# Second attention with row-group scores and V between rotations, and identity products in TensorE's pauses

**Profile.** The page is one execution under the profiler, slowest core; times in us unless marked ns, Lnnn a source line. Parts: engine busy times, 40 slices in busy tenths (PEclk is TensorE's granted clock), DMA queues, the critical chain, the costliest instruction groups (busy, mean ns, idle before and its releaser), DMA issues.

```text
span 931.0 us, 14966 instructions
## 1 busy us (share of the span) xinstructions
PE 773.6 (83%) x5997; PEld 673.1 (72%) x5997; DVE 495.1 (53%) x950; ACT 371.6 (40%) x724; POOL 341.9 (37%) x299
## 2 busy tenths in 40 slices
PE   4875586977889999999957789877999999998547
PEld 3543265654689999999945478657999999996434
DVE  0254458976463333343366464447465665644774
ACT  0121229723235655555410455533444444422220
POOL 0520010896154444444115554445343344401440
PEclk9885788998979999999979999978999999998757
DMA  9400040000004242221050000000423113000000
GB/s 374 161 0 1 1 180 1 0 1 1 0 1 181 75 193 92 91 92 46 1 203 0 1 2 1 1 1 1 168 72 134 68 69 108 30 1 1 3 3 24
DMA packets 11701, 55.43 MB, mean 60 GB/s; under 512 B 2451, under 2 KB 3429, under 8 KB 7537
## 3 DMA queue, kind: packets, MB, share of 16 engines
q1 hardware_dynamic: 11632, 54.49, 15.6%
HBM read 53.90 MB, written 0.58 MB: 59 GB/s over the span
## 4 chain that ended last, share of the span: by engine, by line
PE 62%; DVE 18%; POOL 8%; ACT 5%; issue 3%; DMA 2%; SPq 1%; ACTq 0%; DVEq 0%; POOLq 0%
PE PS L447 59%; POOL bc L1031 4%; POOL bc L1030 2%; DVE bc L1755 2%; DMA ring<-ws_dram 1%; PE PS L457 1%; DMA bc<-w_tok_dram 1%; DVE xn L1474 1%; POOL bc L1061 1%; DVE st L1428 1%; DVE xn L1444 1%; DVE xT L1478 1%; PE PS L632 1%; POOL rstd L986 1%; DVE bc L1771 1%
## 5 line engine op out<-in xcount | busy, mean ns | idle before, releaser
L447 PE MATMUL PS<-bc_r 128*128 128x272 f32 x1568 | 313.8, 292 | 11.4 <-DVE w_in L1840 6.2
L447 PEld LDWEIGHTS PS<-bc_r 128*128 128x128 f32 x1568 | 255.4, 192 | 14.3 <-POOL ring_r L1078 5.8
L447 PE MATMUL PS<-bc_r,ring_r 128*128 128x272 f32 x784 | 227.4, 292 | 0.0
L447 PE MATMUL PS<-bc 32*32 32x68 f32 (+11 forms) x1686 | 139.1, 322 | 49.8 <-DVE bc L1933 14.6
L447 PEld LDWEIGHTS PS<-bc 17*32 17x32 f32 (+8 forms) x1686 | 95.8, 147 | 84.6 <-DVE bc L1933 16.3
L447 PEld LDWEIGHTS PS<-bc_r,ring_r 128*128 128x128 f32 x784 | 150.5, 192 | 0.0
L1041 POOL TENSOR_TENSOR ring_r<-ring,bc_r 128x512 fp32r<-128x512 f32 x64 | 85.7, 1343 | 109.4 <-ACT bc_r L1256 108.4
L1078 POOL TENSOR_TENSOR ring_r<-ring,bc_r 128x768 fp32r<-128x768 f32 x44 | 83.4, 1899 | 109.6 <-ACT bc_r L1351 108.4
L1717 DVE TENSOR_TENSOR bc_r<-w_in,bc_r 128x544 fp32r<-128x544 f32 x64 | 51.2, 801 | 123.4 <-ACT bc_r L1278 123.2
L447 PE MATMUL PS<-ring_r,bc_r 128*128 128x272 f32 x512 | 100.8, 292 | 0.8 <-issue 0.6
L986 POOL TENSOR_TENSOR rstd<-var,cst 119x3 f32<-119x3 f32 (+1 forms) x18 | 15.0, 850 | 216.2 <-DVE var L1435 216.2
(11 more groups left out here) (258 smaller groups left out, 1042.4 us busy)
## 6 DMA issues: line engine op xcount, KB each, us to landing
ring<-ws_dram SPq DMA_DIRECT2D x11, 1536.0 KB, 6.6
ring<-ws_dram SPq DMA_DIRECT2D x16, 1024.0 KB, 4.8
bc<-w_cat_dram SPq DMA_DIRECT2D x1, 3080.0 KB, 16.8
bc<-weight_row SPq DMA_DIRECT2D x8, 272.0 KB, 5.4
bc<-w_o_dram SPq DMA_DIRECT2D x2, 1024.0 KB, 14.0
ring<-w_all_dram SPq DMA_DIRECT2D x8, 256.0 KB, 5.1
bc<-patches_dram SPq DMA_DIRECT2D x1, 1632.0 KB
w_in<-w_in_dram SPq DMA_DIRECT2D x1, 1024.0 KB, 6.0
```

Of the source, the lines that this page charges most:

```text
L447: return nc.tensor.matmul(dst, lhsT, rhs, start=start, stop=stop)
```

**Old kernel.**

| what | us |
|---|---|
| median of three runs | 930.22 |
| the profiled execution, its own time | 932.87 |
| its span in the trace | 931.0 |
| TensorE busy, products | 773.6 (83%) |
| VectorE / ScalarE / GpSimd busy | 495.1 / 371.6 / 341.9 |
| mean granted TensorE clock | 0.907 |
| TensorE waits for normalized tiles (VectorE's L1444), ten times | 21.5 |
| TensorE waits for VectorE's L1540 and L1594 (first layer) | 10.2 and 10.1 |
| TensorE waits for VectorE's L1474 (expert sums), six times | 4.3 |
| TensorE waits for VectorE's L1712 (router weights), once | 2.3 |

**Reference program.**

```python
h = (x - mu) * rsqrt(var + 1e-5) * ln_scale + ln_bias   # x is itself a layernorm of the stream
c_q = h @ w_down_q.T; c_kv = h @ w_down_kv.T             # 256 -> 128
q = rope(heads(c_q @ w_up_q.T)); k = rope(heads(c_kv @ w_up_k.T))
v = heads(c_kv @ w_up_v.T)                               # 128 -> 16 x 64
attn = softmax(q @ k.T / 8)                              # 17 x 17 for each image and head
out = (attn @ v) @ w_out.T + residual
```

**Patch.**

- Scores: no masked copy of q. Four products of 32 rows each, one for each row group, write four banks. One set of score banks in place of three, one bank for the V product's result in place of two, heads in their natural order. The order of ScalarE's steps in a unit is turned round.
- Rotations: 16 half steps over three pairs of banks in place of 8 steps over two sets of four. The ten products for V stand between them, in two banks of their own.
- Normalization: the two layernorms in a row share one set of statistics, and the second one's output is written first, from h.
- The zeroing of the last attention's buffers is cut into four and moved from chunk 6 to chunks 20, 24, 28 and 32 of the second expert layer.
- In the first expert layer the router's weights are transposed at chunks 6 and 7 (were 4 and 5), and both halves of the accumulators are read before either is added. The second layer's spread of router weights comes one load later.
- `keep_busy`: TensorE multiplies the identity by itself into a bank that nobody reads. It stands at ten places in the diff: ahead of seven transposing stages of normalizations (8, 12 or 14 products), at two waits in the first layer (40 and 38) and at one in the last attention (10).

```diff
+        SPARE = {"n0": (7, 8), "n0f": (7, 14), "n1f": (7, 14), "n2b": (7, 14), "n2f": (5, 14), "n3": (7, 14), "n3f": (6, 12)}
...
+            def keep_busy(bank, n):
+
+                for _ in range(n):
+                    mm(PS[:, bank, 0:128], ident, ident)
+
             def norm_T(L):
 
+                if L in SPARE:
+                    keep_busy(*SPARE[L])
...
+                keep_busy(7, 40)
                 pe.wait_ge(sem("f0_sel"), 1)
...
+                keep_busy(7, 38)
                 pe.wait_ge(sem("f0_av"), 1)
...
+                def values2(n):
+
+                    i, g = n // 2, n % 2
+                    if n >= 2:
+                        pe.wait_ge(sem("a2_v_sb"), n - 1)
+                    mm(PS[:N[i], 6 + g, :], cT[:, 1, T0[i]:T0[i] + N[i]], w_uv[:, 512 * g:512 * g + 512])\
+                        .then_inc(sem("a2_v"), 1)
+
+                for n in range(16):
+                    u, s = n // 2, n % 2
                     j, pp = u // 4, u % 4
-                    b = 4 * (u % 2)
-                    if u >= 2:
-                        pe.wait_ge(sem("a2_r"), u - 1)
+                    if n >= 3:
+                        pe.wait_ge(sem("a2_r"), n - 2)
                     for eo in range(2):
-                        for s in range(2):
-                            last = mm(PS[:, b + 2 * eo + s, 0:HALF], (w_uq, w_uk)[j][:, 2 * pp + eo, :],
-                                      half(cT[:, j, :], s))
+                        last = mm(PS[:, 2 * (n % 3) + eo, 0:HALF], (w_uq, w_uk)[j][:, 2 * pp + eo, :], half(cT[:, j, :], s))
                     last.then_inc(sem("a2_eo"), 1)
...
+                    if 4 <= n < 4 + 2 * TILES:
+                        values2(n - 4)
                 pe.wait_ge(sem("a2_v_sb"), 2 * TILES)
+                pe.wait_ge(sem("a2_r"), 16)
                 pe.wait_ge(sem("a2_qk_sb"), 16)
...
-                    if u >= 3:
-                        pe.wait_ge(sem("u_sm"), u - 2)
-
-                    pe.wait_ge(sem("a2_qm"), u + 1)
-                    for m in range(4):
-                        for eo in range(2):
-                            last = mm(PS[:N[i], (0, 1, 6)[u % 3], ROWS * m:ROWS * m + N[i]],
-                                      qm2[:, 8 * (u % 2) + 2 * m + eo, 0:N[i]], k2[:, 2 * m + eo, r], eo == 0, eo == 1)
+                    if u >= 1:
+                        pe.wait_ge(sem("u_sm"), u)
+                    for eo in range(2):
+                        for b in range(4):
+                            w = slice(32 * b, 32 * b + 32)
+                            last = mm(PS[:N[i], b, 0:N[i]], q2[w, 2 * g + eo, r], k2[w, 2 * g + eo, r], eo == 0, eo == 1)
                     last.then_inc(sem("u_s"), 1)
...
+                keep_busy(3, 10)
                 pe.wait_ge(sem("a3_r"), 1)
...
-                    if q == 6 and stop >= 7:
-                        nc.gpsimd.memset(zero3[0], 0.0).then_inc(sem("a3_zero"), 1)
...
+                    if q in ZEROED and stop >= 7:
+                        z = ZEROED.index(q)
+                        nc.gpsimd.memset(zero3[0][:, ZERO * z:ZERO * (z + 1)], 0.0).then_inc(sem("a3_zero"), 1)
...
+                for w, to in ((1, yn), (0, dst)) if L == "n2" else ((0, dst),):
+                    for i in range(TILES):
+                        if i in (0, EARLY):
+                            dve.wait_ge(sem("norm_rstd"), 2 * MEASURED.index(L) + (1 if i == 0 else 2))
+                        V.tensor_scalar(to[:N[i], i, :], src[:N[i], i, :], mv[:N[i], i, 0:1], rstd[:N[i], w, i:i + 1],
+                                        ALU.subtract, ALU.mult).then_inc(sem("norm_xn"), 1)
```

More of the change, by code:

```diff
@@ L24 @@
 EARLY = 3
+LN_EPS = 1e-5
 ROWS = GROUP * SEQ
@@ L136, in build @@
         mv = sb("mv", [TILES, 2])
-        var = sb("var", [TILES])
-        rstd = sb("rstd", [TILES])
+        var = sb("var", [2, TILES])
+        rstd = sb("rstd", [2, TILES])
         w_in = sb("w_in", [KD, 8 * 128])
@@ L272, in build @@
         zero3, _ = carve(BC, A3, [(2 * KD * BATCH * SLOT + QUADS * 192 + 2 * H3 * SLOT,)])
+        ZEROED = (20, 24, 28, 32)
+        ZERO = zero3[0].shape[1] // len(ZEROED)
         (kx3, sm3, p3, pt3, ac3, sq3, aT3), end = carve(
@@ L304, in as_f32, with nth_bn @@
             return ap.bitcast(F32)
-        NORMS = ["n0", "n0f", "n1", "n1f", "n2", "n2b", "n2f", "n3", "n3f"]
+        NORMS = ["n0", "n0f", "n1", "n1f", "n2b", "n2", "n2f", "n3", "n3f"]
         FED = [x for x in NORMS if x != "n2"]
+        SPARE = {"n0": (7, 8), "n0f": (7, 14), "n1f": (7, 14), "n2b": (7, 14), "n2f": (5, 14), "n3": (7, 14), "n3f": (6, 12)}
+        MEASURED = [x for x in NORMS if x != "n2b"]
         def nth(L, i=0):
             return TILES * NORMS.index(L) + i + 1
+        def nth_bn(L, i=0):
+            return TILES * MEASURED.index(L) + i + 1
         def nth_T(L, i=0):
@@ L712, in up1 @@
                                           k == 0 and a == b, k == KD - 1 and a == LO)
-                    if C == 4:
+                    if C == 6:
                         pe.wait_ge(sem("moe_rw"), 1)
                         last = weight_row(E1, range(4), (0, 0, 1, 1))
-                    if C == 5:
+                    if C == 7:
                         last = weight_row(E1, [4], [2])
@@ L789, in probs2 @@
                     for hh in range(4):
-                        last = nc.tensor.transpose(PS[:N[i], 2 + u % 2, 128 * hh:128 * hh + N[i]],
+                        last = nc.tensor.transpose(PS[:N[i], 4 + u % 2, 128 * hh:128 * hh + N[i]],
                                                    p2[:N[i], u % 4, ROWS * hh:ROWS * hh + N[i]], ident[:N[i], :N[i]])
@@ L797, in mix2 @@
                     pe.wait_ge(sem("u_pt"), u + 1)
-                    if u >= 2:
-                        pe.wait_ge(sem("a2_ot"), u - 1)
+                    if u >= 1:
+                        pe.wait_ge(sem("a2_ot"), u)
                     for hh in range(4):
                         q = DH2 * (hh % 2)
-                        last = mm(PS[q:q + DH2, 4 + u % 2, 128 * (hh // 2):128 * (hh // 2) + N[i]],
+                        last = mm(PS[q:q + DH2, 6, 128 * (hh // 2):128 * (hh // 2) + N[i]],
                                   v2[:N[i], i, DH2 * (4 * g + hh):DH2 * (4 * g + hh + 1)],
@@ L875, in _ @@
                 pe.wait_ge(sem("ld_a3"), 128)
-                pe.wait_ge(sem("a3_zero"), 1)
+                pe.wait_ge(sem("a3_zero"), len(ZEROED))
                 for i in range(QUADS):
@@ L984, in rstd_of @@
                 for z, (a, b) in enumerate(((0, EARLY), (EARLY, TILES))):
-                    pool.wait_ge(sem("norm_var"), 2 * NORMS.index(L) + z + 1)
-                    nc.gpsimd.tensor_tensor(rstd[:ROWS, a:b], var[:ROWS, a:b], bc(const("mhalf")[:ROWS, :], [ROWS, b - a]),
+                    pool.wait_ge(sem("norm_var"), 2 * MEASURED.index(L) + z + 1)
+                    w = 2 if L == "n2" else 1
+                    nc.gpsimd.tensor_tensor(rstd[:ROWS, 0:w, a:b], var[:ROWS, 0:w, a:b],
+                                            bc(const("mhalf")[:ROWS, :].unsqueeze(1), [ROWS, w, b - a]),
                                             ALU.pow).then_inc(sem("norm_rstd"), 1)
@@ L1042, in _ @@
                                             ALU.subtract).then_inc(sem("w_lo"), 1)
-                for L in ("n2", "n2b"):
-                    rstd_of(L)
+                rstd_of("n2")
             if stop >= 5:
@@ L1047, in _ @@
                     j, pp = u // 4, u % 4
-                    pool.wait_ge(sem("a2_r"), u + 1)
+                    pool.wait_ge(sem("a2_r"), 2 * (u + 1))
                     dst = (q2, k2)[j]
@@ L1332, in ot2_copy @@
                     A(oT2[:, c:c + 2, 0:N[i]],
-                      PS[:, 4 + u % 2, 0:256].rearrange("p (a b) -> p a b", a=2)[:, :, 0:N[i]], ACT.Copy).then_inc(sem("a2_ot"), 1)
+                      PS[:, 6, 0:256].rearrange("p (a b) -> p a b", a=2)[:, :, 0:N[i]], ACT.Copy).then_inc(sem("a2_ot"), 1)
                 for u in range(units + 4):
+                    if 4 <= u:
+                        ot2_copy(u - 4)
+                    if 3 <= u <= units + 2:
+                        pt2_copy(u - 3)
                     if u < units:
                         exp2(u)
[L1338 to L1343, removed]
             if stop >= 6:
@@ L1434, in norm_stats @@
                         a, b = (0, EARLY) if i - 1 == EARLY else (EARLY, TILES)
-                        V.tensor_scalar(var[:ROWS, a:b], mv[:ROWS, a:b, 1], 1e-5, None, ALU.add).then_inc(sem("norm_var"), 1)
+                        ins = V.tensor_scalar(var[:ROWS, 0, a:b], mv[:ROWS, a:b, 1], LN_EPS, None, ALU.add)
+                        if L == "n2":
+                            ins = V.tensor_scalar(var[:ROWS, 1, a:b], mv[:ROWS, a:b, 1], 1.0 + LN_EPS, LN_EPS * LN_EPS,
+                                                  ALU.mult, ALU.add)
+                        ins.then_inc(sem("norm_var"), 1)
             def norm(L, src, dst, ready=None):
```

(50 more changed lines are left out.)

40 lines of the change are left out of this document (8 added, 32 removed).

**Predicted.** TensorE was taken to set the time, except in pauses between layers and the second attention, where VectorE and ScalarE hand work back. Terms of 5, 4.5, 17, 5, 4 and 12 sum to 47.5 us: 930.2 to about 883, range 866 to 904.

**After the run.** Faster: a run takes 5.7% less time than it did.

The changed kernel takes 877.66 us (median of four runs, 876.2 to 880.22), against 930.42 us for the kernel before (four runs): a ratio of 0.9434, 95% interval 0.941 to 0.9458. On the chip of the last experiments it took 876.05 us against 933.53 us, a ratio of 0.9404 (0.9376 to 0.9433).

The account below looks back on a forecast made before the run.

Parts of the forecast that it names:

- V and rotations: Second attention, before the scores: 8.86 us of V products spread between rotations, GpSimd's last rotation still exposed; 5 us credited.
- Shared statistics: Normalizations before the second attention: V's normalization goes straight from h, dropping the second round at 479.14; 4.5 us.
- Scores: Second attention's twenty units: 32-row products replace masked ones, VectorE sets about 3.3 us a unit instead of 4.4; 17 us.
- How much cheaper a row group is: Second attention's scores: four 32-row products side by side take half or less of the masked products' 31.1 us.
- The memset: Second expert layer: L1458's 4.36 us read as collision with the 5.7 us memset; splitting and moving it frees 5 us.
- Accumulators and router: First expert layer: earlier releases of the accumulators and the later router row give 4 us more.
- The clock: Behind pauses: full speed gives 4 us each near 80 and 620 us, perhaps 20 over all; 12 us credited.
- the place near 620 us: Window at 620 us: clock 0.56 with TensorE 8.73 us busy; full speed would give back 4 us.
- the step that the products fit their pauses and hold the clock: Identity products should fit pauses of 3 to 10 us but may not hold the clock everywhere; 12 us credited.
- The way to the other side: Attention: small-product waits halve the clock, identity products overrun their pauses, time ends near 940 us; chance of slower 0.03.

Follow-up runs that it names:

- the last experiments: Changed kernel run again, 876.05 us; with identity products also ahead of the first scores and in the starting units, 871.54 us; with expert sums in the old order, 883.60 us.
- five profiles of kernels with the products: Changed kernel with masked scores, 892.39 us; masks written unread, 885.15; pause before scores filled, 877.54; starting units filled too, 871.54; old order of expert sums, 883.60.

**Why the prediction was right, and which steps were off.**

The time was forecast at 883 us with a range of 866 to 904; it is 877.7. No single part makes the 52.8 us. By the traces, whose spans differ by 56.9 us, the largest part is the second attention's twenty units of scores, 16.7 us: four 32-row products side by side in place of masked ones over 128 rows, and no masks. The next are the 12.2 us up to the first expert layer's first products, and they are the clock's: identity products fill two pauses of TensorE of 10 us each in the first layer, and without them that point comes at 262.90 us, as in the kernel before, and not at 250.68. Then come 9.1 us in the first expert layer. The first two were each taken away alone, and of the third the order of the sums. With masked 128-row scores put back the kernel took 892.4 us, and its twenty units 81.7 us in place of 70.2; without the identity products it took 891.4 us; with the expert sums in the old order it took 883.6 us and that layer 5.2 us more. In the first and the last of these times 4.9 and 4.7 us lie in the stages up to the second layer's scan, which no edit touched.

- **V and rotations, 5 us forecast, 3.7 in the traces.** The forecast was that the V products, which stood alone for 8.86 us behind the rotations, would hide between them, and that GpSimd's last rotation would stay exposed. The mechanism was right. But TensorE then needs 18.95 us without a break for both, and VectorE's last two half steps and GpSimd's last rotation, 5.6 us, stay between it and the scores. No run put V back alone.
- **Shared statistics, 4.5 us forecast, 4.5 found** (14.75 to 10.27 us from the sums to the low-rank products), read from the traces.
- **Scores, 17 us forecast, 16.7 found, but by another sum.** The step said that VectorE would set a pace of 3.3 us a unit in place of 4.4. Over twenty units that is 22 us and not the 17 that it credited. In fact the units took 3.5 us on the average (70.2 us), for another reason: TensorE's clock fell to 0.50 between 498 and 524 us, and there TensorE, busy 18.1 of 18.1 us from 503.4 on, set a pace of 3.18 us a unit. VectorE's own pace, seen when the clock was held with identity products in the first units, is 2.0 us. So that the size came out is luck: the forecast took VectorE to be slower than it is, put no price on the clock, and credited less than its own pace gives. The fall costs 7.9 us: with the waits ahead of and between the first units filled, the twenty units took 62.3 us in place of 70.2, and the kernel 871.5 us in place of 876.1, although up to the second layer's scan it was 4.7 us longer. Of the 16.7 us, 7.5 are TensorE's cheaper products and 4.0 ScalarE's masks, read from a kernel that wrote the masks without reading them (units of 74.3 us). The other 5.2 us came with the order of ScalarE's steps and what else stayed changed, for which the forecast had no term.
- **How much cheaper a row group is.** The forecast was "half or less", and that was right: at full clock a unit's eight score products took 1.91 us over 128 rows, and 0.72 us in four row groups, 2.7 times less. The Trainium skill's page "TensorEngine Tiling (Array Packing)", under "Theoretical Speedup", gives up to four times where a small dimension is 32 or less. The runs stay below that bound.
- **The memset, 5 us forecast, 6.0 found from the start of the second expert layer to the products behind its router's weights.** The forecast read a VectorE operation of 4.36 us on 20 columns, whose neighbours take 0.19, as held up by GpSimd's memset beside it, and counted on moving the memset away. The reading fits the trace: the operation ended at 640.55 us, when the memset, 634.87 to 640.52, had ended. But in the changed kernel it still takes 1.77 us and ends at 591.91, when a GpSimd subtraction ends (591.88). Two things that the forecast had not counted make up for that. The next VectorE operation took 1.75 us beside such a subtraction (640.49 to 642.29) and takes 0.19 now, so the two together are 4.15 us shorter. And TensorE's wait there fell from 5.6 to 1.5 us: its clock was 0.50 behind the wait, from 643 to 649 us, and is now 1.00, and the products from the wait's end to the same place take 8.9 us in place of 10.9. This was read from the traces; no run put the memset back alone. The Trainium skill's page "SBUF — State Buffer", under "SBUF: two separate sides", says that VectorE and GpSimd share a pair of ports as an exclusive lock for a whole instruction, against VectorE operations in a two-port mode, and against those with two inputs in SBUF where GpSimd's operation reads SBUF. The trace agrees: both ends lie within 0.03 us, three VectorE operations with two inputs ran beside the memset in 0.18 us each, and one waited behind the subtraction. In which mode the operation of 4.36 us ran the trace does not show.
- **Accumulators and router, 4 us forecast, 9.1 found in the first expert layer: the most mis-sized term.** The forecast was that TensorE's six waits for the expert sums, 4.3 us, and one of 2.3 us for the router's weights would shrink. The six waits were right, but with the old order of the sums put back the layer grew by 5.2 us (200.2 to 205.4), 0.9 at each boundary where the wait shows 0.7. The rest, 3.9 us, is not the identity products' work: without them the layer took 199.4 us, though it began at a clock of 0.70. It leaves the later router work. It took away the wait of 2.3 us and the lower clock around it: from 270 to 280 us the kernel before has 0.86, and the kernel without identity products, which has the later router work, 1.00. How the 3.9 us divide was not tested.
- **The clock, 12 us forecast, 13.8 found, but not where it was seen.** The forecast named two places, near 80 and near 620 us, with 4 us to gain in each, perhaps 20 us over all pauses, and credited 12 because the clock might not be held everywhere. Without the identity products the kernel was 11.4 us behind already at the first layer's end, where two pauses of 10 us lie, and 11.0 us behind at the second expert layer. So the place near 620 us gave nothing: the step that the products fit their pauses and hold the clock failed there, with 0.61 granted in that layer's first 5 us against 0.62 without them, and 11.2 us from the attention's last sum to the layer's first products both before and after. In the last attention they even stand on the path for a while: behind its statistics the chain passes through 6.2 us of TensorE where it had a table load and VectorE, and 1.6 us of the lead is lost there and won back behind it. The 11.4 us are not certain in every execution either: in five profiles of kernels with the products the clock fell near 80 us all the same, and of the 11.2 us that they bring up to the end of the second layer's scan 6.2 to 7.1 were left.
- **The way to the other side** was that the clock falls to half through the attention, with 940 us. It did fall, for 26 of the 70 us, and for the reason given, TensorE's waits between small products: with them filled it stayed up. But row-group products at half clock still cost less (1.2 us a unit) than masked ones at full clock (1.91), so the fall took part of the gain and not all.

**What to carry to other kernels.**

When small products are made cheaper, look at the granted clock of that stage afterwards: here TensorE's new waits at the start of the units halved it for 26 us, and filling them with identity products, eighteen ahead of the first unit and sixteen behind the first four, took 7.9 us off the units and 4.5 us off the kernel. Identity products paid here where they filled a pause of 10 us almost to its end (TensorE busy 8.54 of 10 us) and TensorE's own work came right behind; in the middle of the kernel, where another pause followed them, they did not hold the clock and changed nothing. Compare the lengths of the edited stages and not whole times for effects under 5 us: unedited stages moved by as much. And a tiny operation that takes ten times its neighbours' time is waiting: find what ends with it on the other engine.

**What the runs showed of the hardware.**

- The low clock outlasted full occupation. In the changed kernel it was 0.50 from 498 us until 524 us, while TensorE was recorded busy without a gap from 503.4 us on with 32-row score products, transposes and V products, and rose only during the first projection (from 521.3 us, products over 128 rows, 256 columns wide; 0.78 from 524 to 526, then 1.00). What kept it low was not tested. The window with TensorE busy all the time:

```profile
503.40:521.50 18.10, 18.10 (x161) 14.27 (x162) 13.33 (x27) 8.22 (x17) 12.67 (x14) 0.50 0.01 2
```

- With masked scores, over 128 rows, the clock fell in the same pause (0.50 from 502 us), was 1.00 from 508 to 510 us, five microseconds into the units, fell again to 0.50 after TensorE had been busy only 0.46 us of those two, and was 1.00 from 514 to 540. Once it was high, the row-group products ran at 1.00 too, as in the changed kernel from 530 us on:

```profile
530.00:541.00 11.00, 10.62 (x129) 8.19 (x128) 8.32 (x19) 5.29 (x13) 7.48 (x9) 1.00 0.01 1
```

- A GpSimd operation held up one VectorE operation beside it and let others pass. In the kernel before (lines of a timeline, then of the chain) five small operations ran beside the memset, the last of them L1456; L1458 waited for its end, and L1459 for the end of the GpSimd subtraction behind it (640.49 to 642.29):

```profile
634.87 5.65 POOL L1076 MEMSET bc<- 128x6656 f32 x1
635.99 0.18 DVE L1456 TENSOR_TENSOR misc<-misc 119x20 f32<-119x20 f32 x1
636.20 4.35 DVE L1458 TENSOR_SCALAR misc<-misc 119x20 f32<-119x20 f32 x1
...
640.59 1.75 DVE misc L1459
```

and in the changed kernel, where L1465 and L1466 are the same two operations:

```profile
590.04 1.84 POOL L1090 TENSOR_TENSOR ring_r<-ring,bc_r 128x768 fp32r<-128x768 f32 x1 [1.16 <-ACT bc_r L1353]
590.15 1.76 DVE L1465 TENSOR_SCALAR misc<-misc 119x20 f32<-119x20 f32 x1
591.94 0.18 DVE L1466 TENSOR_TENSOR misc<-misc 119x20 f32<-119x20 f32 x1
```

- The same code had its clock fall near 80 us in five kernels' profiles and not in the changed kernel's two, which moved the end of the second layer's scan by 4.1 to 4.9 us. Why is open. The Trainium skill's page "TensorE: Matmul & The Clock Gate", under "What's actually happening", calls the number of slow products at a start run-variable, which would fit a fall that comes and goes while nothing in those stages is edited; nothing here tells whether it is the reason.
